# Fourth stage of a four-layer kernel: gate and up products split into three rounded ones, with the weights' parts written by three engines

## The edit

Gate and up products of the fourth stage are made from two parts of each operand: a high part rounded to float32r and a low part, the rest. Each float32 product becomes three float32r products. ScalarE writes the high parts of the tokens and, for each block, of the gate and the up weights (`wht`, 1408 columns each); VectorE writes the low part of the tokens and of the gate weights (`wlt`), GpSimd that of the up weights. The parts of gate and up weights have one buffer each; the parts of the tokens have two. `upt` is divided into `gatet` and `upt`. The diff leaves out other declarations and the same two weight loads written with the new name of their target.

```diff
...
+        w1 = second_name("w1", 0, E1 * WE1, F32)
+        parts = second_name("parts", HOT0 - 2048, HOT0 + 4096, F32R)
+        turned = second_name("turned", HOT0 + 4096 + WE0 + 1024, HOT0 + 4096 + WE0 + 3072, F32R)
...
-        W1 = S(0, REST)
+        W1 = w1[:, :]
...
-        XT1 = [late(4, 128) for _ in range(2)]
+        WH1 = [parts[:, 4 * I1 * q:4 * I1 * (q + 1)].rearrange("p (a b) -> p a b", a=4) for q in (0, 2)]
+        WL1 = [parts[:, 4 * I1 * q:4 * I1 * (q + 1)].rearrange("p (a b) -> p a b", a=4) for q in (1, 3)]
+        XH1 = [turned[:, 1024 * q:1024 * q + 512] for q in range(2)]
+        XL1 = [turned[:, 1024 * q + 512:1024 * q + 1024] for q in range(2)]
...
@@ -315,10 +328,10 @@
                                 + (f"split.{n + 1} " if n + 1 < E0 else ""), E0) + f"yout.{E0 - 1}"
         pool2 = words(lambda n: (f"fetch.{n + 2} " if n + 2 < E0 else "") + (f"add.{n - 1}" if n else ""), E0) + f" add.{E0 - 1}"
         sp2 = "dw.0 dw.1 fw.2 dw.2 fw.3 " + words(lambda n: (f"dw.{n + 3} " if n + 3 < E0 else "") + (f"fw.{n + 4}" if n + 4 < E0 else ""), E0)
-        pe4 = "turnt.0 " + words(lambda n: f"upt.{n} " + (f"turnt.{n + 1} " if n + 1 < NT else "") + (f"downt.{n - 1} " if n else "") + f"flipt.{n}", NT) + f" downt.{NT - 1}"
-        act4 = "turnt.0 " + words(lambda n: f"silut.{n} " + (f"turnt.{n + 1} " if n + 1 < NT else "") + (f"yt.{n - 1}" if n else ""), NT) + f" yt.{NT - 1}"
-        dve4 = words(lambda n: f"mult.{n} flipt.{n}", NT)
-        pool4 = words(lambda n: (f"fetcht.{n + 2} " if n + 2 < NT else "") + (f"addt.{n - 1}" if n else ""), NT) + f" addt.{NT - 1}"
+        pe4 = "turnt.0 " + words(lambda n: f"gatet.{n} " + (f"turnt.{n + 1} " if n + 1 < NT else "") + f"upt.{n} " + (f"downt.{n - 1} " if n else "") + f"flipt.{n}", NT) + f" downt.{NT - 1}"
+        act4 = "turnt.0 wht.0.0 wht.0.1 " + words(lambda n: f"silut.{n} " + (f"turnt.{n + 1} wht.{n + 1}.0 wht.{n + 1}.1 " if n + 1 < NT else "") + (f"yt.{n - 1}" if n else ""), NT) + f" yt.{NT - 1}"
+        dve4 = "turnt.0 wlt.0.0 " + words(lambda n: (f"turnt.{n + 1} " if n + 1 < NT else "") + f"mult.{n} " + (f"wlt.{n + 1}.0 " if n + 1 < NT else "") + f"flipt.{n} ", NT)
+        pool4 = "wlt.0.1 " + words(lambda n: (f"fetcht.{n + 2} " if n + 2 < NT else "") + (f"addt.{n - 1} " if n else "") + (f"wlt.{n + 1}.1" if n + 1 < NT else ""), NT) + f" addt.{NT - 1}"
         PE = Order({}, PE_1, pe2, PE_3, pe4)
         AC = Order(ACT_N, ACT_1, act2, ACT_3, act4)
         DV = Order(DVE_N, DVE_1, dve2, DVE_3, dve4)
@@ -595,21 +607,21 @@
                     if b == 0:
                         e.wait_ge(s_dve, dve_end3)
                     else:
-                        e.wait_ge(s_act, av("turnt", b - 1))
+                        e.wait_ge(s_dve, dv("turnt", b - 1))
                     flip(e, G1[b % 2], PB[0]).then_inc(s_pe, c.up())
-                elif kind == "upt":
-                    pg, pu = PB[2 + 2 * (b % 2)], PB[3 + 2 * (b % 2)]
-                    e.wait_ge(s_act, av("turnt", b))
-                    if b == 0:
+                elif kind in ("gatet", "upt"):
+                    q = 0 if kind == "gatet" else 1
+                    e.wait_ge(s_dve, dv("turnt", b))
+                    if q == 0:
+                        e.wait_ge(s_dve, dv("wlt", b, 0))
+                    else:
+                        e.wait_ge(l_low, b + 1)
+                    if b >= 2:
+                        e.wait_ge(s_dve, dv("mult", b - 2))
+                    if b == 0 and q == 0:
                         e.wait_ge(l_w1, 64)
-                        e.wait_ge(s_dve, dv("slots"))
-                    if b >= 2:
-                        e.wait_ge(s_dve, dv("mult", b - 2))
-                    r0 = regs[b] = e.value_load(ETK[0:1, b:b + 1], min_val=0, max_val=7 * WE1)
-                    for q, ps in ((0, pg), (1, pu)):
-                        for k in range(4):
-                            r = e.matmul(ps[:, 0:I1], XT1[b % 2][:, k, :], W1[:, bass.ds(r0 + (q * 4 + k) * I1, I1)], start=(k == 0), stop=(k == 3))
-                    r.then_inc(s_pe, c.up())
+                    xh, xl = (x.rearrange("p (a b) -> p a b", a=4) for x in (XH1[b % 2], XL1[b % 2]))
+                    three(e, PB[2 + q + 2 * (b % 2)][:, 0:I1], [(xh[:, k, :], xl[:, k, :], WH1[q][:, k, :], WL1[q][:, k, :]) for k in range(4)]).then_inc(s_pe, c.up())
                 elif kind == "flipt":
                     e.wait_ge(s_dve, dv("mult", b))
                     if b:
@@ -622,9 +634,10 @@
                     e.wait_ge(s_dve, dv("flipt", b))
                     if b >= 2:
                         e.wait_ge(s_act, av("yt", b - 2))
+                    r0 = e.value_load(ETK[0:1, b:b + 1], min_val=0, max_val=7 * WE1)
                     for k in range(3):
                         w = 128 if k < 2 else 96
-                        r = e.matmul(PB[6 + b % 2][:, :], NT1[b % 2][0:w, k, :], W1[0:w, bass.ds(regs[b] + 8 * I1 + k * 512, 512)], start=(k == 0), stop=(k == 2))
+                        r = e.matmul(PB[6 + b % 2][:, :], NT1[b % 2][0:w, k, :], W1[0:w, bass.ds(r0 + 8 * I1 + k * 512, 512)], start=(k == 0), stop=(k == 2))
                     r.then_inc(s_pe, c.up())
                 assert c.n == pe(kind, *at), (kind, at)
 
...
@@ -898,10 +911,23 @@
                     if b >= 2:
                         e.wait_ge(s_pe, pe("upt", b - 2))
                     prev()
-                    e.activation(XT1[b % 2].rearrange("p a b -> p (a b)"), PB[0][:, :], ACT.Copy).then_inc(s_act, c.up())
+                    e.activation(XH1[b % 2], PB[0][:, :], ACT.Copy).then_inc(s_act, c.up())
+                elif kind == "wht":
+                    if b == 0:
+                        e.wait_ge(l_w1, 64)
+                        e.wait_ge(s_pe, pe_end3)
+                        e.wait_ge(s_dve, dve_end3)
+                        e.wait_ge(l_o[0], 128)
+                        e.wait_ge(l_o[1], 128)
+                    else:
+                        e.wait_ge(s_pe, pe("upt" if j else "gatet", b - 1))
+                    if j == 0:
+                        r0 = e.value_load(ETK[0:1, b:b + 1], min_val=0, max_val=7 * WE1)
+                    prev()
+                    e.activation(WH1[j].rearrange("p a b -> p (a b)"), W1[:, bass.ds(r0 + j * 4 * I1, 4 * I1)], ACT.Copy).then_inc(s_act, c.up())
                 elif kind == "silut":
                     tables(SILU)
-                    e.wait_ge(s_pe, pe("upt", b))
+                    e.wait_ge(s_pe, pe("gatet", b))
                     if b >= 2:
                         e.wait_ge(s_dve, dv("mult", b - 2))
                     prev()
@@ -1359,8 +1385,20 @@
                         e.wait_ge(l_o[j % 2], 16 * n)
                     both(AC1[j % 2], PB[j][:, :], TG[:, 3:4], xr[b][:, j, :], ALU.mult, ALU.add)
 
+                elif kind == "turnt":
+                    e.wait_ge(s_act, av("turnt", b))
+                    if b >= 2:
+                        e.wait_ge(s_pe, pe("upt", b - 2))
+                    tensor(XL1[b % 2], PB[0][:, :], XH1[b % 2].bitcast(F32), ALU.subtract)
+                elif kind == "wlt":
+                    e.wait_ge(s_act, av("wht", b, 0))
+                    if b:
+                        e.wait_ge(s_pe, pe("gatet", b - 1))
+                    r0 = e.value_load(ETK[0:1, b:b + 1], min_val=0, max_val=7 * WE1)
+                    tensor(WL1[0].rearrange("p a b -> p (a b)"), W1[:, bass.ds(r0, 4 * I1)], WH1[0].rearrange("p a b -> p (a b)").bitcast(F32), ALU.subtract)
                 elif kind == "mult":
                     e.wait_ge(s_act, av("silut", b))
+                    e.wait_ge(s_pe, pe("upt", b))
                     if b >= 2:
                         e.wait_ge(s_pe, pe("flipt", b - 2))
                     tensor(IN1[b % 2], SL1[b % 2], PB[3 + 2 * (b % 2)][:, 0:I1], ALU.mult)
@@ -1428,6 +1466,14 @@
                     if b >= 2:
                         e.wait_ge(s_pe, pe("turnt", b - 2))
                     e.indirect_dma_start(G1[b % 2], None, HN2, bass.IndirectOffsetOnAxis(ap=IDI[:, b:b + 1], axis=0)).then_inc(l_g[b % 2], 16)
+                elif kind == "wlt":
+                    e.wait_ge(s_act, av("wht", b, 1))
+                    if b:
+                        e.wait_ge(s_pe, pe("upt", b - 1))
+                    else:
+                        e.wait_ge(s_dve, dve_end3)
+                    r0 = e.value_load(ETK[0:1, b:b + 1], min_val=0, max_val=7 * WE1)
+                    e.tensor_tensor(WL1[1].rearrange("p a b -> p (a b)"), W1[:, bass.ds(r0 + 4 * I1, 4 * I1)], WH1[1].rearrange("p a b -> p (a b)").bitcast(F32), ALU.subtract).then_inc(l_low, 1)
                 elif kind == "addt":
                     e.wait_ge(s_act, av("yt", b))
                     if b == 0:
```

More of the change, by code:

```diff
@@ L115, in second_name @@
         def second_name(name, start, end, dt):
+            if start == 0:
+                with nc.sbuf_tensor(name, [128, end], dt) as t:
+                    return t
```

(41 more changed lines are left out.)

## The computation

```python
def _L1_ffn_ref(hidden_states, router_w, gate_w, up_w, down_w, ...):
    x = hidden_states.reshape(-1, h)              # 2048 x 512
    probs = softmax(x @ router_w.T)               # 8 experts
    topk_w, topk_idx = top_k(probs, 2)            # two experts a token, weights renormalised
    def expert_step(acc, ws):                     # gw, uw: 512 x 352, dw: 352 x 512
        gw, uw, dw, ce = ws
        out = silu(x @ gw) * (x @ uw) @ dw
        return (acc + ce[:, None] * out, None)
    moe_out, _ = scan(expert_step, zeros_like(x), (gate_w, up_w, down_w, combine.T))
    shared = silu(x @ s_gate_w + s_gate_b) * (x @ s_up_w + s_up_b) @ s_down_w + s_down_b
    return moe_out + shared
```

## Baseline

| what | value |
|---|---|
| median of three runs | 1168.21 us |
| the profiled execution's own time | 1168.03 us |
| its span in the trace | 1166.2 us |
| granted clock, mean | 0.96 |
| TensorE busy | 1058.0 us (91%) |
| VectorE busy | 500.5 us (43%) |
| ScalarE busy | 334.1 us (29%) |
| GpSimd busy | 288.7 us (25%) |
| gate and up products of stage four (L611) | 194.2 us busy |
| down products of stage four (L627) | 107.1 us busy |

### Its profile

How to read it: one execution, slowest core, us unless ns; L and a number is a source line. 1 busy time by engine, 2 the same in 40 slices (tenths; PEclk the granted TensorE clock), 3 DMA queues, 4 the chain that set the end, 5 groups by cost and what they waited for, 6 DMA issues and landing times.

```text
span 1166.2 us, 13312 instructions
## 1 busy us (share of the span) xinstructions
PE 1058.0 (91%) x4453; PEld 710.6 (61%) x4453; DVE 500.5 (43%) x1240; ACT 334.1 (29%) x531; POOL 288.7 (25%) x243
## 2 busy tenths in 40 slices
PE   1886899989989999996999999899699999999995
PEld 0533444479878889882576757565366565665653
DVE  3677778734434554443784567123211111111110
ACT  1435434023333443330344332210022222222121
POOL 0000000125535555541020022002123332332322
PEclk9977899989989999999899999899799999999998
DMA  9511003399999999957305031358522333323330
GB/s 320 185 54 64 19 21 111 132 319 274 288 294 258 261 266 278 261 100 201 134 9 118 28 37 10 45 231 282 216 51 54 65 60 62 66 57 68 57 66 8
DMA packets 57089, 158.27 MB, mean 136 GB/s; under 512 B 11795, under 2 KB 12307, under 8 KB 51616
## 3 DMA queue, kind: packets, MB, share of 16 engines
q1 hardware_dynamic: 32000, 90.11, 23.2%
q0 software_dynamic: 21056, 44.66, 19.9%
q10 hardware_dynamic: 3968, 22.66, 5.4%
HBM read 116.20 MB, written 45.80 MB: 139 GB/s over the span
## 4 chain that ended last, share of the span: by engine, by line
PE 71%; DMA 10%; DVE 9%; ACT 4%; issue 3%; POOL 1%; ACTq 1%; SPq 0%; POOLq 0%; DVEq 0%
PE pb L611 16%; PE pb L482 10%; PE pb L627 8%; PE pb L339 5%; PE pb L341 5%; PE pb L340 5%; PE pb L584 5%; DMA big<-hn_rows,big 4%; PE pb L346 4%; PE pb L401 3%; PE pb L433 2%; DVE big L942 2%; DVE big L934 2%; DMA big<-in_ctx 2%; PE pb L467 1%
## 5 line engine op out<-in xcount | busy, mean ns | idle before, releaser
L611 PE MATMUL pb<-big 128*128 x624 | 194.2, 465 | 2.0 <-ACT big L901 1.6
L482 PE MATMUL pb<-big 128*128 128x192 f32 x1024 | 174.0, 329 | 7.5 <-DVE big L946 6.2
L482 PEld LDWEIGHTS pb<-big 128*128 128x128 f32 x1024 | 169.2, 192 | 13.6 <-issue 11.0
L611 PEld LDWEIGHTS pb<-big 128*128 128x128 f32 x624 | 117.0, 192 | 61.8 <-issue 5.1
L339 PE MATMUL pb<-bigr 128*128 128x512 f32 (+2 forms) x320 | 131.4, 411 | 1.5 <-DVE big L938 0.9
L340 PE MATMUL pb<-bigr 128*128 128x512 f32 (+2 forms) x320 | 126.7, 396 | 0.0
L341 PE MATMUL pb<-bigr 128*128 128x512 f32 (+2 forms) x320 | 126.6, 396 | 0.0
L1395 POOL DMA_INDIRECT big<-hn_rows,big x64 | 61.8, 966 | 254.0 <-DVE big L942 226.8
L1411 POOL DMA_INDIRECT acc_rows<-big x64 | 93.9, 1467 | 124.2 <-ACT big L779 110.4
L934 DVE TENSOR_TENSOR big<-big,pb 128x352 f32<-128x352 f32 (+4 forms) x70 | 29.9, 427 | 195.3 <-ACT big L908 184.7
L1438 POOL DMA_INDIRECT out<-big x39 | 61.8, 1586 | 206.9 <-ACT big L914 201.4
(11 more groups left out here) (137 smaller groups left out, 1189.0 us busy)
## 6 DMA issues: line engine op xcount, KB each, us to landing
big<-in_we SPq DMA_DIRECT2D x32, 1024.0 KB, 8.4
rawr<-in_we SPq DMA_DIRECT2D x32, 512.0 KB, 5.2
big<-in_we ACTq DMA_DIRECT2D x1, 8704.0 KB, 33.6
hn_rows<-big SPq DMA_DIRECT2D x32, 256.0 KB, 2.5
big<-acc_rows SPq DMA_DIRECT2D x32, 256.0 KB, 4.1
acc_rows<-big SPq DMA_DIRECT2D x28, 256.0 KB, 2.7
big<-in_we ACTq DMA_DIRECT2D x1, 6528.0 KB, 28.5
big<-in_x SPq DMA_DIRECT2D x4, 1024.0 KB, 15.3
```

The costliest lines, as they stand in the source:

```text
L482: r = e.matmul(ps[:, m * CAP:(m + 1) * CAP], WR[b % 4][:, at_:at_ + 128], XT[b % 2][:, k, :], start=(k == 0), stop=(k == 3))
L611: r = e.matmul(ps[:, 0:I1], XT1[b % 2][:, k, :], W1[:, bass.ds(r0 + (q * 4 + k) * I1, I1)], start=(k == 0), stop=(k == 3))
```

## Expected

The prediction took a ring through GpSimd to bound the fourth stage: 8.0 us plus the subtraction, 1.6 to 3.3 above 8.08 over 38 blocks, about 5 for the first block; 1288 us near the slow bound, range 1238 to 1345.

## On the chip

The edit cost 18.1% of the run time.

The changed kernel takes 1379.28 us (median of four runs, 1376.56 to 1383.63) against 1167.28 us before: ratio 1.181, 95% interval 1.176 to 1.186, some 212 us slower. The profiled execution's span is 1374.7 us, 208.5 above the 1166.2 of before.

What follows compares the result with a forecast made beforehand.

Steps and rivals of the forecast that it cites:

- 24 rounded products: Fourth stage, gate and up on TensorE: 0.16 us each at 352 columns, 3.8 us a block in place of 4.9.
- its own period: TensorE's time per block of the fourth stage with the rounded products, if nothing else holds it: 7.0 us.
- A new ring: Fourth stage, from the up weights' single buffer: down, scaled copy, scatter-add, subtraction, next up; 9.7 to 11.4 us a block.
- GpSimd's subtraction of 1408 columns: Low part of the up weights: 1.7 us at VectorE's rate, 3.4 at twice that; 3.1 by the skill's figure.
- The ring takes 8.0 us and the subtraction: Fourth-stage sum per block: down 2.6, copy 0.69, wait 0.82, scatter-add 1.59, up 1.9, handovers some 0.4, plus the subtraction.
- lost clock: TensorE's clock falling in its new idle time in the fourth stage; could carry the time further, no size given.
- The way to the other side: Scatter-add doesn't delay GpSimd's subtraction: ring 5.6 us plus subtraction, TensorE limits at 7.0 to 7.3, about 1130; faster by over 1%: 0.06.

## Afterwards

### Why the prediction was wrong

The main cause of the 212 us: GpSimd's scatter-add to the output stands in its list between the end of the up products and GpSimd's subtraction for the next block, whose buffer is single. That makes a ring of up, down, ScalarE's scaled copy, scatter-add, subtraction (each waits for the one before it, and up for the subtraction), which takes 13.65 us a block where TensorE alone took 8.08; 5.57 us more in each of 38 blocks are 212. With the scatter-add moved one block later, and nothing else changed, the kernel took 1189.1 in place of 1379.3 us. About 84 of these 190 us are TensorE's clock: with the idle gap filled by products that nothing uses and the ring left as it was, the kernel took 1295.5 us.

Point by point, as the prediction had it:

- *TensorE is the limit before, at 8.08 us a block, and 24 rounded products take 3.8 us in place of 4.9, its own period 7.0 us.* The products start 0.16 us apart, as estimated. With both subtractions on VectorE the block took 7.39 us, 0.4 us more than the sum: the first product of each twelve takes longer, so that gate and up came to 2.0 us each in place of 1.9, and the 4.9 us they replace are the length of the old record, while the next transposes start 4.73 us after its start. The kernel took 1147.1 us, 1.5% faster than before.
- *A new ring from the end of up through down, scaled copy, scatter-add and subtraction sets the block's length.* Right: in the changed kernel each of these steps starts within 0.83 us of the end of the one before it (the subtraction just before the scatter-add's record ends), and with the scatter-add one block later the ring of 13.65 us was gone.
- *GpSimd's subtraction of 1408 columns takes 1.7 to 3.4 us, near the slow end.* Right: it took 3.2 us alone. In the changed kernel its record has 3.75 us, of which 0.56 lie over the scatter-add's record (1114.48 + 1.61 against a start at 1115.53); from the end of the scaled copy to the end of the subtraction are 5.63 us, where the 0.82 us to the scatter-add, its 1.59 us and 3.2 give 5.6. The Trainium skill, GPSIMD Engine Reference, Elementwise — side-by-side cycle accounting, gives 4497 ns for 2048 elements, by which the estimate was 3.1 us; the 3.2 us agree.
- *The ring takes 8.0 us and the subtraction, 11.1 us with the 3.1 that its 1288 us rest on.* This step failed, in its two terms of TensorE. Up was put at 1.9 and took 3.86 us, down was put at 2.6 and took 3.33, since after the 3.76 us of idle the granted clock was 0.50 (1.2 GHz) through up and the first part of down; all other terms together came out 0.14 us below the sum. The prediction named lost clock as something that could carry the time further and gave it no price, though its own ring of 11 us against 7 us of TensorE's work meant a gap of 4 us in every block, and though the trace of before had a price. At the start of its fourth stage TensorE had been idle three times within 12 us, for 3.56, 4.70 and 1.63 us, and the same gate and up products that take 4.90 us later on took 7.93, with a granted clock of 0.50 from 835 to 840 us:

```profile
834.37 7.93 PE L611 MATMUL pb<-big 128*128 x16 [1.63 <-ACT big L901]
```

  With the gap filled the block was 11.2 us and the kernel 1295.5 us: the sum of 1288 us was, within 8 us, that of a kernel that keeps its clock. The half clock, which stood over up in 36 of the 39 blocks, added 84 of the missing 91 us, and put the time 34 us above the range's upper end. The Trainium skill, TensorE: Matmul & The Clock Gate, Part 1: The HAM clock gate (the "warmup" mystery), says that "the default state is throttled, and activity releases the throttle"; this trace agrees, with 0.50 after the gap and 1.00 later in the same block, once TensorE was at work.
- *The way to the other side: the scatter-add does not hold the subtraction up, and the kernel takes about 1130 us.* It did hold it up, by 0.83 + 1.05 us before the subtraction's record and by the 0.56 us that the two records share.

What was left after the scatter-add had moved is a second ring, which the prediction did not have: GpSimd's subtraction, up, ScalarE's high part of the up weights, and a load of the block's offset to a register, 0.96 us, which stands behind GpSimd's wait for that high part. At 8.39 us it was still above the 8.08 of before. With the scatter-add one block later and the load ahead of the wait as well, the kernel took 1167.8 us, the same as before the change (ratio 1.0015, 0.998 to 1.005), at 7.87 us a block. From 1379.3 down to the 1147.1 us with VectorE doing the subtraction the differences from one kernel to the next are: clock 84, scatter-add's place at full clock 106, register load 21, and a last 21 us between GpSimd and VectorE as the engine of the subtraction (with VectorE the scatter-add stands in its old place). Taken in another order the parts could come out otherwise.

### What to carry to other kernels

When work is given to an idle engine, write down the ring that its single buffer closes, with every step that stands ahead of the new one in that engine's list, a DMA issue and a register load among them, and compare the ring with the busiest engine's own time; the idle engine's mean load (here 30% of the span with the new work) says nothing. When the ring is longer, work out the gap it leaves on TensorE, and take TensorE's links at half the clock if the trace at hand shows that such gaps cost it: here that was 84 of 212 us. A step that is off the path, as the scatter-add was, is best put where its result is late anyway.

### What the runs showed of the hardware

- A kernel can get faster by more work: six float32 products of 352 columns in each gap took 84 us off, with the clock at 1.00. A gap of about 1.0 us in each block of 8.4 us (the scatter-add one block later) left the clock at 1.00, one of 3.76 us in each 13.65 us brought its mean to 0.75.
- GpSimd's float32 subtraction of 1408 columns took 3.19 us when VectorE's subtraction had ended before it, and 3.93 us with 0.87 us of overlap, VectorE's staying at 1.63 us either way. Over the blocks of two traces the time above 3.19 us follows the overlap (0.30 us of it 3.38, 0.56 3.63, 1.01 4.06, 1.55 4.60), so GpSimd nearly stood still for as long as VectorE's subtraction, begun earlier, went on. The same shows on a scatter-add's issue in the kernel with both subtractions on VectorE: 2.02 us in place of 1.61, while the second of VectorE's pair ran beside its first part (999.43 to 1001.05 against a start at 1000.50). The Trainium skill, GPSIMD Engine Reference, Specifications, lists contention of GpSimd with VectorE's instructions that have two SBUF inputs; these rows agree.
- The same register load on GpSimd's sequencer took 0.29 us in the changed kernel and in the one with the load ahead of the wait, and 0.96 us, in 32 of 39 blocks, with the scatter-add one block later and the load behind the wait. All 32 ran beside VectorE's subtraction of the gate weights, and nearly all of the short ones beside none; but a few beside it took only 0.29 to 0.61 us, so whether that is the reason stays open.
